# Re-ordering the loads beside an attention kernel's last chunk, mixing in place, and moving one scaling from VectorE to ScalarE

**Profile.** The page is one execution under the profiler, slowest core; times in us unless marked ns, Lnnn a source line. Parts: engine busy times, 40 slices in busy tenths (PEclk is TensorE's granted clock), DMA queues, the critical chain, the costliest instruction groups (busy, mean ns, idle before and its releaser), DMA issues. The chain is left out here.

```text
span 1425.0 us, 23201 instructions; the slowest of 8 cores (1389.0 to 1425.0 us)
## 1 busy us (share of the span) xinstructions
PE 1113.1 (78%) x6255; PEld 503.9 (35%) x6255; DVE 745.1 (52%) x1773; ACT 552.9 (39%) x1310; POOL 272.6 (19%) x298
## 2 busy tenths in 40 slices
PE   5689989769635743958877989968999998687772
PEld 2334334323311321423333444434555554332231
DVE  5027767557837852562843566422333332276687
ACT  2326547455532622524434111134555553221112
POOL 3101111111101102022112102012222222184310
PEclk9899999889656956978998999989999999898896
DMA  9989999996893478574775999588666779799995
GB/s 144 162 113 159 127 149 148 136 136 94 125 140 76 140 116 166 153 140 92 162 177 124 170 193 191 121 260 282 236 235 234 237 229 279 272 314 327 322 336 202
DMA packets 148089, 264.30 MB, mean 185 GB/s; under 512 B 23728, under 2 KB 77744, under 8 KB 147968
## 3 DMA queue, kind: packets, MB, share of 16 engines
q0 software_dynamic: 68256, 137.07, 53.5%
q1 hardware_dynamic: 79712, 125.74, 28.7%
HBM read 267.45 MB, written 91.75 MB: 252 GB/s over the span
## 5 line engine op out<-in xcount | busy, mean ns | idle before, releaser
L1720 PE MATMUL ps<-sdw,hsr 128*128 128x512 bf16 x512 | 127.2, 413 | 39.0 <-DVE y1r L1994 37.9
L1648 PE MATMUL ps<-wxs,xT 128*128 x632 | 153.0, 386 | 5.0 <-DMA wxs<-wb_sp 4.0
L935 ACT ACTIVATE p_b<-ps_sc,mn_sb 128x128 bf16<-128x128 f32 x256 | 91.8, 363 | 139.9 <-DVE mn_sb L1155 138.7
L1493 POOL DMA_INDIRECT xr<-y1b_sp,tok x79 | 74.8, 947 | 261.3 <-PE tr L1657 197.1
L1972 DVE TENSOR_TENSOR h<-sg,ps 128x256 bf16<-128x256 bf16 x79 | 33.3, 421 | 168.1 <-ACT sg L1744 168.1
L1152 DVE COPY_PREDICATED ps_sc<-pick,ps_sc 128x256 f32<-128x256 uint32 x128 | 54.5, 426 | 99.9 <-PE ps_sc L556 99.4
L1999 DVE SCALAR_TENSOR_TENSOR y1r<-cg,wk,y1r 128x1024 f32<-128x1024 f32 x64 | 82.2, 1284 | 39.9 <-DMA cg<-ys_sp,slotu 35.8
L1648 PE MATMUL ps<-wxs,hT 128*128 x316 | 84.1, 390 | 24.0 <-DVE yb L1986 20.0
L1720 PEld LDWEIGHTS ps<-sdw,hsr 128*128 128x128 bf16 x512 | 52.6, 105 | 114.0 <-issue 65.1
L351 POOL TENSOR_TENSOR xres<-xres,outbrep 128x1024 f32<-128x1024 f32 x16 | 37.8, 2359 | 276.8 <-DMA xres<-x_own 276.8
L340 POOL DMA_DIRECT2D ring<-x_oth x56 | 39.5, 707 | 253.4 <-PE ps_pool L467 239.8
(11 more groups left out here) (231 smaller groups left out, 1938.7 us busy)
## 6 DMA issues: line engine op xcount, KB each, us to landing
ys_sp<-yb SPq DMA_DIRECT2D x79, 512.0 KB, 3.5
ring<-x_oth POOLq DMA_DIRECT2D x56, 512.0 KB, 12.9
wb_sp<-wx_in POOLq DMA_DIRECT2D x16, 768.0 KB, 11.4
wxs<-wx_in POOLq DMA_DIRECT2D x12, 768.0 KB, 42.2
xres<-x_own SPq DMA_DIRECT2D x16, 512.0 KB, 8.8
y_sp<-y1f SPq DMA_DIRECT2D x16, 512.0 KB, 3.6
hsr<-hs_sp SPq DMA_DIRECT2D x16, 512.0 KB, 15.0
y1r<-y_sp SPq DMA_DIRECT2D x16, 512.0 KB, 12.1
```

Of the source, the lines that this page charges most:

```text
L935: a = e.activation(out=p_b[:, G % 2, hh * 128:(hh + 1) * 128], in_=ps_sc[G % 2][:, hh * 256 + 128:hh * 256 + 256], func=AF.Exp, bias=mn_sb ...
L1493: e.indirect_dma_start(out=xr[i % 3][:], out_offset=None, in_=d["y1b_sp"], in_offset=bass.IndirectOffsetOnAxis(ap=tok[:, i:i + 1], axis=0) ...
L1648: m = e.matmul(out, x, wxs[at // 512][:, bass.DynSlice(off, 512)], start=start, stop=stop)
L1720: m = e.matmul(psd[T % 2][nh][:], hsr[:, T % 4, c, :], sdw[:, c, nh * 512:(nh + 1) * 512], start=(c == 0), stop=(c == 15))
```

**Old kernel.**

| what | value |
|---|---|
| median of three runs | 1429.63 us (1428.9 to 1435.71) |
| the profiled execution: its own time | 1426.56 us |
| its span, slowest core (7) | 1425.0 us |
| spans of the 8 cores | 1389.0 to 1425.0 us |
| PE / DVE / ACT / POOL busy | 1113.1 / 745.1 / 552.9 / 272.6 us |
| last chunk on core 7 | about 360 to 520 us |
| PE busy, 400 to 437 us | 13.35 of 37 us |
| PE busy, 520 to 560 us | 12.27 of 40 us |
| PE busy, 560 to 760 us | 157.47 of 200 us |
| DMA share, 400 to 437 / 437 to 470 / 520 to 560 us | 1.00 / 0.15 / 1.00 |

**Computes.**

```python
local  = _local_attention(heads(q), heads(k), heads(v))   # softmax over a window of 128
pooled = x.reshape(B, nlat, chunk, D).mean(axis=2)
lattn  = softmax(where(lat_allowed, lscores, NEG))
remote = (lattn @ rv) @ rout_w + rout_b
gate   = sigmoid(local @ gl_w + remote_h @ gr_w)
mixed  = gate * local + (1.0 - gate) * remote_h
x = layernorm(x + (mixed @ out_w + out_b))
x = layernorm(x + ffn(x))      # shared expert (gate, up, down) + 16 routed experts, top 4
```

**Patch.** SyncE reads chunk 0 back before it stores chunk 2, loads `xres` only once that store has landed, and stores chunk 3 one tile later, behind the fifth tile's `xres`. GpSimd adds the bias of tiles 0 and 1 and issues the first part of `gu` ahead of the six `wb_sp` copies, and the third part of `gu` no longer waits for a store. A new placing of the buffers allows this. The mix is written over `localre`, so the next read into that buffer waits for the output projection. In the last chunk ScalarE scales P.

```diff
@@ buffers (the others move with them)
-    local_sb = [... at(140), ... at(118)]      -    ring = AT("ring", ..., at(148))
+    local_sb = [... at(184), ... at(134)]      +    ring = AT("ring", ..., at(80))
-    mixed = [AT("mixed0", [128, 8, 512], BF16, at(40)), AT("mixed1", [128, 8, 512], BF16, at(136))]
@@ gpsimd_a
         e.dma_start(out=outw[:], in_=R3(d["out_w"])).then_inc(k.s_outw, 16)
+        e.wait_ge(s_outb, 16)
+        add_bias(0)
+        add_bias(1)
+        e.wait_ge(s_lre[1], 16)
+        load_gu(0)
         for T in range(6):
             keep_bf16(T)
-        e.wait_ge(s_outb, 16)
-        for T in range(4):
+        for T in range(2, 6):
             add_bias(T)
         e.wait_ge(sc_mm, 128)
-        for i, (j0, j1) in enumerate(GU_GROUPS[:3]):
-            if i == 1:
-                e.wait_ge(pv_mm, 128)
-            if i == 2:
-                e.wait_ge(k.s_locsp[1], 32)
-            e.dma_start(out=k.gu[:, j0:j1]...)
-        for T in range(4, 16):
+        load_gu(1)
+        e.wait_ge(pv_mm, 128)
+        load_gu(2)
+        for T in range(6, 16):
             add_bias(T)
-            if T >= 6:
-                keep_bf16(T)
+            keep_bf16(T)
@@ sync_a
         store(1)
-        store(2)
...
             if c >= 2:
-                e.wait_ge(mix, 8 * (c - 1))
+                e.wait_ge(out_mm, 8 * (c - 1))
...
         load_local(0)
-        e.wait_ge(sc_mm, 96)
-        e.wait_ge(pv_mm, 96)
+        store(2)
         e.dma_start(out=outbrep[:], in_=d["outbrep_in"]).then_inc(s_outb, 16)
+        e.wait_ge(k.s_locsp[0], 32)
         load_x(0)
         load_x(1)
         load_local(1)
         for T in range(16):
-            if T == 3:
+            if T in (3, 7):
+                load_local(T // 4 + 2)
+            if T == 4:
                 store(3)
-            if T in (2, 6):
-                load_local(T // 4 + 2)
@@ scalar_a
         def exps(c, g):
             e.wait_ge(mx, G + 1)
+            if G >= 98:
+                e.wait_ge(nm, G - 1)
...
+        def scale(G):
+            e.wait_ge(rv_ok, G - 95)
+            e.wait_ge(bt_mm, G - 2)
+            for hh in range(2):
+                a = e.activation(out=pn_b[:, G % 3, hh * 128:(hh + 1) * 128],
+                                 in_=p_b[:, G % 2, hh * 128:(hh + 1) * 128], func=AF.Copy,
+                                 scale=rvv[:, G % 4, hh:hh + 1])
+            a.then_inc(nm, 1)
...
+            if 97 <= G < NG + 1:
+                scale(G - 1)
@@ vector_a, norms, behind the reciprocal
+            if G >= 96:
+                e.sem_inc(rv_ok, 1)
+                return
@@ mixes (vector_a) and outs (tensor_a)
-                e.tensor_tensor(out=mixed[c % 2][:, f, :], in0=pm_sb[:, f % 2, :], in1=remote[:, f, :],
+                e.tensor_tensor(out=localre[:, c % 2, f, :], in0=pm_sb[:, f % 2, :], in1=remote[:, f, :],
-                m = e.matmul(ps_out[...], mixed[b % 2][:, cc, mt * 128:(mt + 1) * 128],
+                m = e.matmul(ps_out[...], localre[:, b % 2, cc, mt * 128:(mt + 1) * 128],
```

More of the change, by code:

```diff
@@ L148, in attention @@
     qkvw = AT("qkvw", [128, 3, 8, 1024], BF16, at(0))
-    k_bd = [AT("k_bd0", [128, 8, 2, 640], BF16, at(48)), AT("k_bd1", [128, 8, 2, 640], BF16, at(88))]
+    k_bd = [AT("k_bd0", [128, 8, 2, 640], BF16, at(48)), AT("k_bd1", [128, 8, 2, 640], BF16, at(104))]
     rqw = AT("rqw", [128, 8, 256], BF16, at(68))
[L151 to L161, removed]
+    p_b = AT("p_b", [128, 2, 256], BF16, at(74))
+    pn_b = AT("pn_b", [128, 3, 256], BF16, at(75))
+    pT_b = AT("pT_b", [128, 2, 512], BF16, at(76.5))
+    pooledlm = AT("pooledlm", [128, 512], BF16, at(78.5))
+    mn_sb, ssum, rvv = (AT(n, [128, 4, 2], F32, at(79.5) + 32 * i) for i, n in enumerate(("mn_sb", "ssum", "rvv")))
+    ring = AT("ring", [128, RN, 2, 1024], BF16, at(80))
+    q_sb = [AT("q_sb0", [128, 8, 512], BF16, at(166)), AT("q_sb1", [128, 8, 512], BF16, at(96))]
+    v_sb = [AT("v_sb0", [128, 5, 1024], BF16, at(174)), AT("v_sb1", [128, 5, 1024], BF16, at(124))]
+    local_sb = [AT("local_sb0", [128, 8, 512], BF16, at(184)), AT("local_sb1", [128, 8, 512], BF16, at(134))]
+    xfm = [AT("xfm0", [128, 8, 512], BF16, at(142)), AT("xfm1", [128, 8, 512], BF16, at(150))]
+    xown = AT("xown", [128, 4, 1024], BF16, at(158))
     rkvw = xown[:].rearrange("p a (b m) -> p (a b) m", m=512)
@@ L168, in attention @@
     remote = AT("remote", [128, 8, 512], BF16, at(32))
-    mixed = [AT("mixed0", [128, 8, 512], BF16, at(40)), AT("mixed1", [128, 8, 512], BF16, at(136))]
[L170 to L177, removed]
+    y1f = AT("y1f", [128, 2, 1024], F32, at(40))
+    outbrep = AT("outbrep", [128, 1024], F32, at(48))
+    routw = AT("routw", [128, 2, 1024], BF16, at(52))
+    lsc = AT("lsc", [128, 2, 8, 64], F32, at(56))
+    pm_sb = AT("pm_sb", [128, 2, 512], F32, at(60))
+    lpn = AT("lpn", [128, 2, 8, 64], BF16, at(64))
+    lpT = AT("lpT", [128, 2, 512], BF16, at(66))
+    d_bf = AT("d_bf", [128, 2, 512], BF16, at(68))
     k.gu = AT("gu", [128, 16, 2, 8, 128], BF16, GU_OFF)
@@ L180, in attention @@
     fth = AT("fth", [128, 512], F32, GU_OFF + 52 * KB)
-    fgu = AT("fgu", [128, 512], F32, GU_OFF + 54 * KB)
+    fgu = AT("fgu", [128, 512], F32, GU_OFF + 62 * KB)
     k.y1fm = AT("y1fm", [128, 8, 2048], BF16, Y1FM_OFF)
@@ L187, in attention @@
     t["vbrep"] = AT("vbrep", [128, 1024], F32, low)
[L188 to L191, removed]
+    t["maskA0B"] = AT("maskA0B", [128, 512], BF16, at(72))
+    t["rvb"] = AT("rvb", [128, 256], F32, at(73))
+    t["pooledfm"] = AT("pooledfm", [128, 8, 64], BF16, at(70))
+    t["zpool"] = zpool = AT("zpool", [128, 64], BF16, at(79.75))
     latout = S("latout", [128, 2, 512], BF16)
@@ L225, in attention @@
     pr_mm, pr_act, pr_dve = k.sem("pr_mm"), k.sem("pr_act"), k.sem("pr_dve")
-    tail_cp = k.sem("tail_cp")
+    tail_cp, rv_ok = k.sem("tail_cp"), k.sem("rv_ok")
     pool_mm, own_pl, plm = k.sem("pool_mm"), k.sem("own_pl"), k.sem("plm")
@@ L347, in keep_bf16, with load_gu @@
                         ).then_inc(k.s_wb, 16)
+        def load_gu(i):
+            j0, j1 = GU_GROUPS[i]
+            e.dma_start(out=k.gu[:, j0:j1].rearrange("p j a b x -> p (j a) (b x)"),
+                        in_=d["gu_in"][2 * j0:2 * j1].rearrange("n p m -> p n m")).then_inc(k.s_gu[i], 16)
         def add_bias(T):
@@ L357, in gpsimd_a @@
         e.dma_start(out=outw[:], in_=R3(d["out_w"])).then_inc(k.s_outw, 16)
+        e.wait_ge(s_outb, 16)
[3 more added lines that the diff above has]
+        load_gu(0)
         for T in range(6):
             keep_bf16(T)
-        e.wait_ge(s_outb, 16)
-        for T in range(4):
+        for T in range(2, 6):
             add_bias(T)
         e.wait_ge(sc_mm, 128)
-        for i, (j0, j1) in enumerate(GU_GROUPS[:3]):
-            if i == 1:
-                e.wait_ge(pv_mm, 128)
-            if i == 2:
-                e.wait_ge(k.s_locsp[1], 32)
-            e.dma_start(out=k.gu[:, j0:j1].rearrange("p j a b x -> p (j a) (b x)"),
-                        in_=d["gu_in"][2 * j0:2 * j1].rearrange("n p m -> p n m")).then_inc(k.s_gu[i], 16)
-        for T in range(4, 16):
+        load_gu(1)
+        e.wait_ge(pv_mm, 128)
+        load_gu(2)
+        for T in range(6, 16):
             add_bias(T)
-            if T >= 6:
-                keep_bf16(T)
+            keep_bf16(T)
             if T >= 8:
@@ L710, in outs @@
             for cc in range(8):
-                m = e.matmul(ps_out[out_bank(T, nh)][:], mixed[b % 2][:, cc, mt * 128:(mt + 1) * 128],
+                m = e.matmul(ps_out[out_bank(T, nh)][:], localre[:, b % 2, cc, mt * 128:(mt + 1) * 128],
                              outw[:, cc, nh * 512:(nh + 1) * 512], start=(cc == 0), stop=(cc == 7))
@@ L1220, in mixes @@
                 e.wait_ge(s_lre[c % 2], 16 * (c // 2 + 1))
-                if c >= 2:
-                    e.wait_ge(out_mm, 8 * (c - 1))
             for f in (f0, f0 + 1):
```

**Forecast.** No engine was full beside the last chunk; two whole-core stalls and, between them, a busy VectorE bound it. Terms -44.8 - 5 + 8, about -42 us, gave 1388 us, 8 times in 10 between 1372 and 1408.

**Effect.** Run time went down by 2.7%.

The changed kernel took 1393.22 us (median of four runs, 1390.71 to 1410.13) where the kernel before took 1429.27 us in the four runs beside it: 36.1 us less, a ratio of 0.973 with a 95% interval of 0.968 to 0.978. The forecast was 1388 us, between 1372 and 1408.

The account below looks back on a forecast made before the run.

Parts of the forecast that it names:

- 44.8 us of two stalls: Beside the last chunk: TensorE's 21.9 us wait for chunk 0's read and VectorE's 22.9 us wait behind it both go.
- 5 us less through VectorE: In the last chunk: VectorE loses 0.42 us a group, 13.4 us in all, of which 5 us was counted as gain.
- 8 us given back: Tiles 0 to 3: gu's first part and the copies run while xres is fetched; a 5 to 10 us wait may return.
- first stall: In the last chunk: TensorE stands 21.9 us for chunk 0's read, as outw, routw and six wb_sp copies fill DMA engines.
- second stall: Behind the last chunk: VectorE waits 22.9 us for GpSimd's bias addition, as GpSimd waits 22.0 us for chunk 3's store.
- strongest way to a kernel that is no faster: Copies delay each of four tiles 10 to 15 us, in-place mix makes two stages wait; near 1440 us; slower 0.04.

**Why the prediction was right, and where it was not.**

The prediction said 1388 us: 44.8 us of two stalls gone, 5 us less through VectorE, 8 us given back. The kernel went from 1429.3 to 1393.2 us.

**The main cause is that two stalls of the whole core went, 37.9 us as the mean over the 8 cores.** Before, TensorE stood 18.0 us in the last chunk until chunk 0 had been read back (`localre`). Behind the chunk VectorE, and TensorE behind it, stood 19.9 us, because GpSimd waited for a store before it added the output bias. In the changed kernel both waits are 0. With both causes of the first put back (the store ahead of the read, and the six copies of expert weights ahead of both), TensorE waited 19.1 us again and the chunk grew from 142.7 to 159.5 us. With GpSimd's old program put back behind the chunk, VectorE waited 22.7 us and that stretch grew from 231.7 to 248.4 us. This part of the forecast held. Its size, 44.8 us, was read from the one core on which the two together were longest.

**The reason given for the first stall's going was half of it.** The prediction laid the late read to the weights and the six copies, which fill the DMA engines, and gave two things as one cure: a read 10 us sooner, and copies that come later. Each is enough alone. With the copies moved back alone nothing was lost (ratio 0.977 with and without), as the read was still issued 2 us ahead of them and landed in 8.6 to 14.6 us; with the order of SyncE moved back alone it landed in 15.1 to 22.1 us, and nobody waited. Only with both, when the read was issued behind the copies, did it take 48 to 58 us. It is the place behind the copies that costs.

**For the second stall the prediction saw the wait, and not what set its length.** The stall is as long as the store takes to land. With GpSimd waiting for the store again and the biases behind it, but one part of `gu` fewer beside the store, the store landed in 11.8 us and 7.4 of some 17 us came back. With two parts of `gu` around the store, as in the kernel before, it landed in 21.4 us and the rest came back. The change did not make the store faster: in the changed kernel it took 20.9 us, 19.7 before. Nobody waits for it any more, and that is the gain of this part of the change.

**The step that failed is the 5 us through VectorE.** The scaling of P was taken off it and given to ScalarE. With the scaling back on VectorE the ratio was 0.977 again, and the chunk took 141.8 us against 142.7: a gain of at most some 2 us, not clear of noise. VectorE was busy 30.6 of 35 us in part of the chunk, and the prediction took that for a bound, and ScalarE for an engine with room. But with 14.7 us less to do in the chunk, VectorE stood idle 15.6 us more. TensorE waited 9.0 us less for the transposed P, and 6.7 us more for outputs of ScalarE and 2.9 us more for those of VectorE's first norm, so that its idle time in the chunk was 54.2 us, as with the scaling on VectorE (54.1). ScalarE had become busier by some 26 us, as each scaling took 0.40 us there and not the 0.27 us at which it was priced. That ScalarE's longer work is why its other outputs came late is read from these waits; it was not tried singly.

**What was given back was forecast as 8 us; the traces give 3.4 and 8.1 us.** Of the 37.9 us of the two stalls, the chunk and the stretch behind it became 34.5 us shorter in the first profile of the changed kernel and 29.8 us in its repeat. In the chunk of the repeat, where the stall had been 18.0 us and 12.6 us were gained, two things come to about the 5.4 us that came back. VectorE's waits for the residual input (`xres`), foreseen, are 3.8 us (0 to 9.8 by core). Another 1.8 us is an operation of VectorE that grew, its write of the normed rows: the four in the chunk took 1.27 us each instead of 0.84. It grows where GpSimd's bias addition, which now falls beside it, has begun before it. On the slowest core of the first profile (timeline, then the group: busy, mean ns | idle before), GpSimd's operation starts at 457.63 us and VectorE's at 457.64 us:

```profile
457.63 2.34 POOL L355 TENSOR_TENSOR xres<-xres,outbrep 128x1024 f32<-128x1024 f32 x1 [49.34 <-DMA xres<-x_own]
```

```profile
457.64 2.88 DVE L1278 TENSOR_SCALAR y1bf<-y0b,rstd,nmr 128x1024 bf16<-128x1024 f32 x1
```

```profile
L1278 DVE TENSOR_SCALAR y1bf<-y0b,rstd,nmr 128x1024 bf16<-128x1024 f32 x4 | 7.0, 1750 | 0.1
```

With the store put ahead of the read again and GpSimd's later work moved out of the chunk, both went: that write took 0.81 us, nobody waited for the residual in the chunk, and the chunk took 137.0 us instead of 142.7. The waits (3.8 us) and the longer writes (1.9 us) make 5.7 us, the whole of this difference. How they divide was read from the traces and not tried singly.

So the total came near in part by luck. The stalls were 6.9 us smaller than the forecast took them, as the mean of the cores, and the 5 us of VectorE did not come; both misses are of the size by which the time of the changed kernel moves between two sets of runs (1393.2 and 1401.1 us).

The in-place mix cost nothing that a trace shows: over the whole span of the changed kernel the only wait for `localre` on any core was GpSimd's 1.1 to 1.7 us ahead of `gu`, and the stretch behind the chunk came back to 248.4 us, the old figure, with GpSimd's old program and the in-place mix together.

The prediction's strongest way to a kernel that is no faster, copies that delay each of four tiles by 10 to 15 us, happened in small: at most 10.0 us in all on one core.

**What to carry to other kernels.**

When a transfer is late, look at what was issued ahead of it and not only at the sum of the traffic: an issue 12 us sooner was worth as much here as moving 4.5 MB away. A wait in the program of an engine that only helps (GpSimd for a store) can hold the whole core, so put what others wait for ahead of it. And an engine that is 88% busy is not yet the bound: before moving work off it, look at what the others wait for, and whether they will wait as long for the engine that gets the work.

**What the hardware showed that was not expected.**

A transfer issued behind a full set of others can hold more than itself. With the read issued behind the copies, SyncE's issue of the 512 KB that follow the read took 20.95 us, where it took 0.94 us in the changed kernel, and the 1 MB read landed in 57.5 us instead of 11.1. Copies ahead of that issue are not enough: with the read ahead of the copies, and the 512 KB behind them, the issue took 0.7 to 1.4 us. The Trainium skill, "DMA: Bandwidth & Descriptors", section "Queues, rings and completion order", states that each DMA engine goes round robin between the queues it has work for, packet by packet. The runs neither confirm nor refute that rule. They show that another queue alone did not keep the read from waiting: it was issued by SyncE, the copies by GpSimd, and it still took five times as long.

A VectorE operation of 0.81 us took 2.88 us when a GpSimd operation of 2.34 us had begun 0.01 us earlier. The Trainium skill, "SBUF — State Buffer", section "Who interferes with whom", says that GpSimd and VectorE in a two-port mode share one pair of ports, that "Whoever issues first gets the shared pair for the whole instruction", and that the other is blocked. The trace agrees in kind: 2.34 us of being blocked and 0.81 us of own work would be 3.15 us, where the trace gives 2.88 us, so that VectorE's operation ended 0.55 us after GpSimd's. It is so the other way round too: on core 3 of the same execution VectorE's operation began 0.10 us ahead of GpSimd's and took its 0.81 us, and GpSimd's took 2.92 us.
